# Attention scores by rows with transposed differences, or by keys in row tiles with a transposed maximum

### What does this kernel compute?

```python
def xattn(q, k, v):
    qh = (q @ Wq + bq).reshape(B, S, H, D_K).transpose(0, 2, 1, 3)
    kh, vh = k @ Wk + bk, v @ Wv + bv            # [B, 77, 16]
    scores = einsum('bhqd,bkd->bhqk', qh, kh) / sqrt(D_K)
    p = softmax(scores, axis=-1)
    out = einsum('bhqk,bkd->bhqd', p, vh)
    return out.transpose(0, 2, 1, 3).reshape(B, S, H * D_K) @ Wo + bo
x = x + xattn(layernorm(x), ctx, ctx)
x = x + relu(layernorm(x) @ W1 + b1) @ W2 + b2
```

### What was edited?

The diff makes the precise scores with keys on the partitions. A first, coarse set of scores by rows (high parts only) is still made, for the row maxima. Four transposes bring a block's maxima onto partitions. The precise scores are then made in four rounds: a round handles heads of one half and one parity, as four row tiles of 32 partitions, each writing 77 x 512 to a bank of its own, in three passes, and a fourth matmul per row tile subtracts the maxima. One exponential per round covers 77 x 2048. The products with the values are fp32 instead of split fp32r, in four column tiles of 32 outputs; half of each tile's outputs are denominators. ScalarE and VectorE then separate numerators from denominators by masks and a shuffle. The block loop is written out for all blocks. Low halves of the probabilities, subtracted scores and their transposes are gone.

```diff
+ROW = 32
+PAIRS = P // ROW
+PARS = 2
+ROUNDS = HALVES * PARS
+MROW = PAIRS * KEYS
...

...
+        k_par = sb("k_par", [P, 2, PARS, KEYS], F32R)
...
+        minus_row = sb("minus_row", [P, ROUNDS], F32)
...
+        smax = sb("smax", [P, NT, P])
+        maxT = sb("maxT", [P, BLK], F32R)
+        e_sb = sb("e_sb", [KEYS, ROUNDS, PAIRS, BLK])
...
-            def scores(u):
+            def query(m):
+                mm3(s_ps[:, query_bank(m), :], lambda a, c: wq[:, a, c, m * P:(m + 1) * P],
+                    lambda b, c: xnT[:, b, c, :], range(KC)).then_inc(q_ps, 1)
+            def row_scores(u):
                 hf, t = divmod(u, NT)
-                for j in range(2):
-                    for a in (HI, LO):
-                        last = nc.tensor.matmul(s_ps[:, 2 * (u % 2) + j, 0:GROW],
-                                                qT[:, 2 * hf + j, t * P:(t + 1) * P],
-                                                k_cur[:, a, :, :].rearrange("p h k -> p (h k)"),
-                                                start=(a == HI), stop=(a == LO))
+                for par in range(PARS):
+                    last = nc.tensor.matmul(s_ps[:, 2 * (u % 2) + par, 0:MROW],
+                                            qT[:, HI, hf, t * P:(t + 1) * P],
+                                            k_diag[:, par, :, :].rearrange("p h k -> p (h k)"),
+                                            start=True, stop=True)
                 last.then_inc(score_ps, 1)
+            def transpose_maxima(i):
+                eng.wait_ge(max_done, 8 * i + 8)
+                for t in range(NT):
+                    last = nc.tensor.transpose(t_ps[:, 0, t * P:(t + 1) * P], smax[:, t, :], ident[:, :])
+                last.then_inc(maxT_ps, 1)
+            def column_scores(i, r):
+                hf, par = half_parity(r)
+                if r == 0:
+                    eng.wait_ge(maxT_done, i + 1)
+                    eng.wait_ge(kp_ready, i + 1)
+                else:
+                    eng.wait_ge(e_done, 4 * i + r)
+                for n, (a, b) in enumerate(PASSES):
+                    for j in range(PAIRS):
+                        rows = slice(j * ROW, (j + 1) * ROW)
+                        nc.tensor.matmul(s_ps[0:KEYS, j, :], k_par[rows, a, par, :], qT[rows, b, hf, :],
+                                         start=(n == 0), stop=False)
+                for j in range(PAIRS):
+                    rows = slice(j * ROW, (j + 1) * ROW)
+                    last = nc.tensor.matmul(s_ps[0:KEYS, j, :], pick_max[rows, r, :], maxT[rows, :],
+                                            start=False, stop=True)
+                last.then_inc(st_ps, 1)
+            def values(i, r):
+                hf, par = half_parity(r)
+                eng.wait_ge(e_done, 4 * i + r + 1)
+                if r == 0:
+                    eng.wait_ge(v_ready, i + 1)
+                if r == 2:
+                    eng.wait_ge(log_done, 4 * i + 1)
+                    eng.wait_ge(even_done, 2 * i + 1)
+                if r == 3:
+                    eng.wait_ge(log_done, 4 * i + 2)
+                    eng.wait_ge(num_done, 2 * i + 1)
+                for j in range(PAIRS):
+                    last = nc.tensor.matmul(t_ps[j * ROW:(j + 1) * ROW, par, :],
+                                            v_cur[:, par, :, :].rearrange("k a d -> k (a d)"),
+                                            e_sb[:, r, j, :], start=True, stop=True)
+                last.then_inc(pv_ps, 1)
...
-            def transpose_unit(i, k, ffn):
-                eng.wait_ge(sub_done, 8 * i + k + 1)
-                if ffn and k >= 1:
-                    eng.wait_ge(e_done, 8 * i + k)
-                if not ffn and k >= 2:
-                    eng.wait_ge(e_done, 8 * i + k - 1)
-                if not ffn and k == 1:
-                    eng.wait_ge(v_rows_made, 1)
-                for c in range(PC):
-                    last = nc.tensor.transpose(subT(ffn, k)[:, c * P:(c + 1) * P],
-                                               s_sub[:, k % 2, c * P:(c + 1) * P], ident[:, :])
-                last.then_inc(subT_ps, 1)
-                if k + 2 < UNITS:
-                    scores(k + 2)
+                mm3(out, hidden_rows, lambda b, k: w2[:, b, k, :], range(FC)).then_inc(y_ps, 1)
             def step(i, ffn, more, ffn_before=True):
                 if ffn and not ffn_before:
                     eng.wait_ge(w_lo_pool, 1 + len(pieces))
                 for k in range(UNITS):
                     if ffn:
                         ffn_in(i - 1, k, ffn_before)
-                    transpose_unit(i, k, ffn)
-                eng.wait_ge(v_ready, i + 1)
-                for g in range(4):
-                    hf, gg = divmod(g, 2)
-                    if gg == 0:
-                        for pool in (False, True):
-                            units = [u for u in range(NT * (hf + 1)) if (u in pool_units(i)) == pool]
-                            if units:
-                                eng.wait_ge(*prob_low_done(i, units[-1]))
-                    mm3(s_ps[:, values_bank(g), :], lambda a, j: v_cur[:, gg, j, a, :],
-                        lambda b, j: pT[:, b, hf, 2 * gg + j, :], range(PAIRS)).then_inc(pv_ps, 1)
-                    if more and g == rows_after(ffn):
-                        transpose_rows(xn, xn_done, xnT_ps, i + 1)
+                    if k + 2 < UNITS:
+                        eng.wait_ge(max_done, 8 * i + k + 1)
+                        row_scores(k + 2)
+                    if k == UNITS - 2:
+                        transpose_maxima(i)
+                column_scores(i, 0)
+                if ffn:
+                    ffn_out(0, waits=8 * (i - 1))
+                column_scores(i, 1)
+                values(i, 0)
+                column_scores(i, 2)
+                values(i, 1)
+                column_scores(i, 3)
+                values(i, 2)
+                values(i, 3)
+                if more:
+                    transpose_rows(s_ps, xn, xn_done, xnT_ps, i + 1)
+                if ffn:
+                    ffn_out(1)
+                elif more:
+                    keep_warm(WARM_ROWS)
+                if more:
+                    eng.wait_ge(xnT_lo, 2 * (i + 2))
+                    query(0)
+                    if not ffn:
+                        query(1)
                 if not ffn:
-                    keep_warm(WARM_ROWS)
-                    eng.wait_ge(xnT_lo, 2 * (i + 2))
-                    eng.wait_ge(att_done, 4 * i + 2)
-                    queries()
                     eng.wait_ge(w_lo_pool, 1)
-                else:
-                    eng.wait_ge(h_lo, 8 * i)
-                    ffn_out(0)
-                    if more:
-                        ffn_out(1)
-                        eng.wait_ge(xnT_lo, 2 * (i + 2))
                 eng.wait_ge(att_lo, 2 * (i + 1))
                 for tp in range(2):
                     for t in (2 * tp, 2 * tp + 1):
@@ -392,17 +356,14 @@
                                    lambda a, c: attT[:, a, c, t * P:(t + 1) * P],
                                    lambda b, c: wo[:, b, c, :], range(KC))
                     last.then_inc(o_ps, 1)
-                if not ffn:
-                    scores_0(i + 1)
-                    keep_warm(WARM_ROWS2)
-                elif more:
-                    queries()
+                if ffn and more:
+                    query(1)
+                if ffn:
                     ffn_out(2)
                 else:
-                    ffn_out(1)
-                    ffn_out(2)
-                transpose_rows(xn2, xn2_done, x2nT_ps, i)
-                if ffn and more:
+                    keep_warm(WARM_ROWS2)
+                transpose_rows(t_ps, xn2, xn2_done, x2nT_ps, i)
+                if more:
                     scores_0(i + 1)
                 if ffn:
                     ffn_out(3)
@@ -410,20 +371,17 @@
                     scores_1(i + 1)
...
+            def maxima(i):
+                eng.wait_ge(maxT_ps, i + 1)
+                nc.scalar.activation(maxT[:, :], t_ps[:, 0, :], ACT.Copy).then_inc(maxT_done, 1)
+            def exponentials(i, r):
+                eng.wait_ge(st_ps, 4 * i + r + 1)
+                nc.scalar.activation(e_sb[:, r, :, :], s_ps[0:KEYS, :, :], ACT.Exp, scale=SCALE).then_inc(e_done, 1)
+            def log_of(i, hf, par):
+                eng.wait_ge(pv_ps, 4 * i + 2 * hf + par + 1)
+                nc.scalar.activation(logs[:, par, :], t_ps[:, par, :], ACT.Ln, scale=par_mask[:, 1 - par:2 - par],
+                                     bias=par_mask[:, par:par + 1]).then_inc(log_done, 1)
+            def even_numerators(hf):
+                nc.scalar.activation(num_even[:, hf, :], t_ps[:, 0, :], ACT.Copy,
+                                     scale=par_mask[:, 0:1]).then_inc(even_done, 1)
+            def inverse(i, hf):
+                eng.wait_ge(den_done, 2 * i + hf + 1)
```

(183 more changed lines are left out.)

242 lines of the change are left out of this document (79 added, 163 removed).

### What does the profiler show before the change?

One profiled execution on the slowest core, in us unless ns is written; L12 is line 12 of the kernel. 1 busy time (PEld: TensorE's weight loads), 2 busy tenths in 40 slices (PEclk: granted clock), 3 DMA queues, 4 the chain that ended last, 5 costly groups with the idle time before them and its releaser, 6 DMA issues.

```text
span 453.9 us, 7222 instructions
## 1 busy us (share of the span) xinstructions
PE 412.9 (91%) x2546; PEld 356.2 (78%) x2546; DVE 364.0 (80%) x612; ACT 253.5 (56%) x433; POOL 216.4 (48%) x185
## 2 busy tenths in 40 slices
PE   7975979989998999989999899979999899999997
PEld 6863768769886888769887688868897698878977
DVE  4899598886998699985998879985899869875551
ACT  2793618852388335862388523873358633884270
POOL 3689326852098223952168520981239520781020
PEclk9998899989999999999999999998999999999999
DMA  5800010000100020000100010000200000000101
GB/s 125 254 1 1 1 46 2 0 1 30 65 0 2 1 69 23 0 0 23 46 23 0 0 63 29 0 0 0 69 23 0 0 23 5 19 1 1 46 1 46
DMA packets 13303, 11.85 MB, mean 26 GB/s; under 512 B 2739, under 2 KB 13031, under 8 KB 13287
## 3 DMA queue, kind: packets, MB, share of 16 engines
q1 hardware_dynamic: 12743, 11.60, 8.2%
q10 hardware_dynamic: 544, 0.03, 0.1%
HBM read 7.44 MB, written 4.19 MB: 26 GB/s over the span
## 4 chain that ended last, share of the span: by engine, by line
PE 44%; DVE 36%; issue 12%; ACT 5%; DMA 1%; POOL 1%; DVEq 0%; SPq 0%; ACTq 0%; POOLq 0%
PE g_ps L284 20%; PE s_ps L284 10%; DVE s_sub L671 6%; DVE smax L667 6%; PE t_ps L292 5%; DVE vy L614 4%; DVE st L600 3%; DVE qT L635 3%; PE s_ps L306 3%; PE t_ps L349 3%; DVE count L726 3%; PE t_ps L284 3%; DVE xn L622 2%; DVE x L719 2%; DVE y L612 2%
## 5 line engine op out<-in xcount | busy, mean ns | idle before, releaser
L824 POOL TENSOR_TENSOR hT<-h_f,hT 128x512 fp32r<-128x512 f32 x56 | 88.6, 1582 | 100.1 <-ACT h_f L509 98.1
L284 PE MATMUL g_ps<-x2nT,w 128*128 128x512 f32 x384 | 99.2, 395 | 0.8 <-DVE x2nT L628 0.8
L284 PEld LDWEIGHTS g_ps<-w,hT 128*128 128x128 f32 x672 | 81.4, 189 | 1.4
L284 PE MATMUL g_ps<-w,hT 128*128 128x256 f32 x672 | 82.0, 279 | 0.0
L284 PEld LDWEIGHTS g_ps<-x2nT,w 128*128 128x128 f32 x384 | 68.9, 188 | 13.9 <-ACT h_f L509 1.4
L284 PE MATMUL s_ps<-pT,v_cur 128*128 128x512 f32 x288 | 75.8, 421 | 0.0
L518 ACT ACTIVATE pT<-t_ps 128x640 fp32r<-128x640 f32 x60 | 42.3, 705 | 47.3 <-PE t_ps L349 46.2
L284 PEld LDWEIGHTS s_ps<-pT,v_cur 128*128 128x128 f32 x288 | 57.3, 203 | 11.9
L644 DVE TENSOR_TENSOR pT<-e_f,pT 128x640 fp32r<-128x640 f32 x43 | 58.2, 1355 | 7.4 <-ACT e_f L522 7.4
L667 DVE TENSOR_REDUCE smax<-s_ps 128x8 f32<-128x616 f32 x64 | 50.4, 788 | 4.5 <-PE s_ps L306 4.1
L671 DVE TENSOR_TENSOR s_sub<-s_ps,smax 128x616 f32<-128x616 f32 x64 | 50.8, 794 | 2.6
(11 more groups left out here) (89 smaller groups left out, 570.3 us busy)
## 6 DMA issues: line engine op xcount, KB each, us to landing
x_sb<-in_x_dram SPq DMA_DIRECT2D x7, 512.0 KB, 3.6
out_dram<-x2b SPq DMA_DIRECT2D x14, 256.0 KB, 2.1
w_raw<-in_L_ffn_W_dram SPq DMA_DIRECT2D x2, 1024.0 KB, 8.3
x_sb<-in_x_dram SPq DMA_DIRECT2D x2, 256.0 KB, 3.2
out_dram<-x2b SPq DMA_DIRECT2D x4, 128.0 KB, 1.7
ctx_sb<-in_ctx_dram SPq DMA_DIRECT2D x1, 308.0 KB
wq_raw<-in_L_xattn_Wq_dram SPq DMA_DIRECT2D x1, 256.0 KB, 5.7
wo_raw<-in_L_xattn_Wo_dram SPq DMA_DIRECT2D x1, 256.0 KB, 5.0
```

The lines of the kernel that those rows point to most:

```text
L284: last = nc.tensor.matmul(o, lhs(a, s), rhs(b, s), start=(j == 0), stop=(j == n - 1))
L824: nc.gpsimd.tensor_tensor(hT[:, LO, k, :], h_f[:, k % 2, :], f(hT[:, HI, k, :]), ALU.subtract).then_inc(h_lo, 1)
```

### How long did it take before?

| What | Value |
|---|---|
| Time, median of 3 runs | 453.94 us (453.88 to 454.91) |
| Span of the profiled execution | 453.9 us |
| TensorE matmuls busy | 412.9 us, 91% |
| TensorE weight loads busy | 356.2 us, 78% |
| VectorE busy | 364.0 us, 80% |
| ScalarE busy | 253.5 us, 56% |
| GpSimd busy | 216.4 us, 48% |

### Faster or slower?

Run time went down by 6.5%.

The changed kernel takes 425.42 us (median of 4 runs, 423.71 to 427.06), the kernel before 454.43 us beside it. The ratio is 0.9346, with a 95% interval of 0.9321 to 0.9372. The profiled execution's span is 423.1 us.

What follows compares the result with a forecast made beforehand. TensorE and VectorE were taken to pace the unit stretch; 13.7 + 14 + 22.5 = 50.2 us a block, 3.5 less, seven times over 24 us, with first-block and overlap losses, gave 432 us, range 410 to 472.

Steps and rivals of the forecast that it cites:

- the unit stretch: A block's eight units, full on TensorE and VectorE: 20.1 us before, 13.7 after, 6.4 less.
- a round's scores: In each of four new rounds, 16 matmuls of 512 columns, row tiles running together: 0.9 to 1.2 us.
- its exponential: In each new round, one exponential over 2048 columns that the round waits for: about 1.7 to 2.2 us.
- its values: In each new round, fp32 products with the values in column tiles, estimated at four passes: about 1 us.
- the four rounds with a feed-forward tile among them: After the units of a block: rounds plus 2.8 us of feed-forward tile take about 14 us.
- The way to a slower kernel that the prediction feared: In the rounds, row and column tiles don't overlap: block about 65 us, kernel 540; slower in general had chance 0.26.
- The rest of a block: What is neither unit stretch nor rounds in a block: put at 22.5 us.
- 2 us more waiting than before: From the last values through logarithm, sum, shuffle, exponential, product and split: about 2 us of added waiting.
- The 1.4 us of idle time before the products with the values: In each block, idle time that the change removes along with 9.5 us of products with the values.
- one block of 53.7 us: Block repeat time from transpose to transpose, taken before the change; 3.5 us less after, seven times over 24 us.
- the written-out block loop: The block loop written out for all blocks: taken as nothing.

### Why was the prediction right?

**What bound the kernel.** The prediction said that the unit stretch, in which a block's eight units and the hidden layer of the block before are made, was paced by TensorE and, as much, by VectorE, and that it would shrink from 20.1 to 13.7 us. It shrank from 20.12 to 13.31 us. This is the main cause of the gain: some 6.8 us in each of the seven blocks that have a hidden layer among their units, because transposes and half of the row scores left TensorE and the subtraction and low halves left VectorE together. With TensorE's unit work alone put back the stretch took 19.33 us, TensorE being busy all through, and the kernel 471.6 us; with VectorE's alone put back it took 19.73 us, VectorE being busy for 19.13, and the kernel 488.7 us. Taking away one engine's share alone would have left the other's, and a kernel slower than the one before.

**What the new rounds cost.** The prediction gave a round's scores 0.9 to 1.2 us, its exponential 1.7 to 2.2, its values about 1, and the four rounds with a feed-forward tile among them about 14 us. Measured were 1.16 to 1.19 at full clock, 1.87, 1.06 and 14.5 us.

**The condition.** All of that hung on row and column tiles working at the same time. With all scores taken from one row tile a round's scores took 3.89 us at full clock and 7.1 us at half, and the kernel 582.2 us; with the value matmuls over the full width, a round's values took 3.70 us and the kernel 490.2 us. The way to a slower kernel that the prediction feared is thus real and large. Its price, 65 us for a block and 540 for the kernel with scores and values both one after the other, was too small: its own terms, 15 us instead of about 4 for each of the two, add up to 72 us a block if nothing hides, and it left out the clock. It didn't happen because tiles do overlap, by a factor of 3.3 for scores and 3.5 for values.

**Terms that were mis-sized.** The rest of a block, what is neither unit stretch nor rounds, was put at 22.5 us, with 2 us more waiting than before around the normalisation of the attention; its own terms (53.7 - 20.1 - 9.5 - 1.4 - 2.8 + 2) give 21.9, and it took 15.48 + 4.80 = 20.28 us. The 1.4 us of idle time before the products with the values is not in the rows that it named: they have 0.0 there, and TensorE's wait was one of 1.93 us for the next norm, behind three quarters of the products. The waits of TensorE in the 15.48 us are 1.38, 0.33 and 0.90 us, or 2.6 together, while in the block before TensorE waited 1.93 us for the next norm and was idle for 1.06 more after it: the new path costs no more waiting than the old one. The other way, one block of 53.7 us stood for all; blocks alternated between 53.7 and 52.1, 52.7 on average over the middle five, and the longer ones had a granted clock of 0.50 for a few microseconds, in which nine matmuls took 3.65 us instead of 2.08. The two errors partly cancel: 50.2 was predicted and 48.1 measured for a block, a saving of 4.6 us instead of 3.5 over the middle five. The first block saved 5.1 us, and the last, which had not been looked at by itself, lost 1.7: 45.8 us before and 47.5 after. No run tried why that one lost, but the two traces show where. Its unit stretch got shorter by 6.8 us like the others, and what follows it longer by 8.4. Before, its products with the values took 8.3 us without a wait for another norm; now its rounds take 11.5 besides their feed-forward tile, 3.2 more. The output projection, with the wait before it, was this in the kernel before (first line) and after (second):

```profile
415.84 3.09 PE L284 MATMUL t_ps<-wo,attT 128*128 128x256 f32 x24 [0.66 <-DVE attT L650]
...
384.62 4.60 PE L227 MATMUL t_ps<-wo,attT 128*128 128x256 f32 x24 [3.19 <-DVE attT L621]
```

The wait is 2.5 us longer (in the other blocks the next block's transposes and a query stand there), and the projection 1.5 us, with a mean granted clock of 0.62 from 384.60 to 389.05 instead of a full one. The wait for the second norm makes the last 1.2 us. The prediction had no term for the clock at all; it also stood at 0.50 from about 23 to 50 us of the new kernel, in the first block.

**What was taken as nothing.** The prediction gave the written-out block loop no gain. Alone, it moved the old kernel by a factor of 1.0017 (0.9998 to 1.0037).

### What carries over to other kernels?

Where two engines are full in the same stretch, count what a change takes from each in that stretch: the smaller of the two reliefs is the gain, and here either engine's old load alone kept it at 19 to 20 us. Matmuls that use only 32 partitions, or give only 32 outputs, pay if they fall on different row or column tiles: four such value matmuls took 1.06 us side by side and 3.70 over the full width. With the scores one after the other this change was a loss (582 us), and so it was with the values one after the other (490 us). What leaves one stretch can partly return as a chain in another: behind the units, where scores now wait for an exponential each, a block got 3.4 us longer, half of the 6.8 us, and TensorE's idle time there went from 3.0 to 5.6 us.

### What did the runs show that I had not expected?

Matmuls for different row tiles ran together in both orders of the queue that were tried. Queued tile by tile, four in a row for the same 32 partitions, they kept the kernel's time (426.5 us against 425.4). The last matmuls of the four tiles, which stood fourth, eighth, twelfth and sixteenth in the queue, still ran side by side, after all twelve others had started.

In the kernel with all scores from one row tile, the granted clock was 0.50 over ten microseconds (320 to 330 us) in which TensorE was busy for 9.90, when all it did were matmuls from 32 partitions one after the other and value products of 77 x 32. It had fallen at 315 us, after 15 us in which TensorE was busy for 14.06 and in which it had been at 0.50 once already, for 3.4 us; in the unit stretch before that, with 128 x 128 matmuls, it was 1.00. A busy TensorE thus doesn't prove a full clock; the profile has to be asked for both. The changed kernel has a case of a low clock too: in its first block's rounds, between which no feed-forward tile lies, the window below has a clock of 0.50 and a round's scores take 1.57 + 0.46 us instead of 1.2. There TensorE had been busy for only 1.87 of the 3.8 us before the rounds, so that case may have another start.

```profile
23.79:37.76 13.97, 11.76 (x84) 3.91 (x88) 7.49 (x16) 8.61 (x10) 8.93 (x8) 0.50 0.00 0
```

VectorE's subtraction over 128x640 between two tiles in SBUF took 0.81 us at its shortest and up to 1.9 us in the kernel with VectorE's removed work put back; before the change its mean was 1.36. GpSimd at work beside it does not by itself make it long: some lay beside a GpSimd subtraction of the hidden layer for over 0.8 of their length and took 0.82 us. But then the GpSimd instruction was the long one, 1.83 to 1.85 us, and where VectorE's took 1.84 to 1.86 us, GpSimd's took 1.30. One of the two was drawn out each time; no run isolated this.
